# Expert layers in a jax-style model kernel: units ordered by slot half, fetched rows added on VectorE, seven products whose result nobody reads

## The chip, the cores and the metric

The kernel is one program on 1 core of a Trainium2 chip. It runs a small hybrid model of eight layers in one launch. The metric is the device time of one execution in microseconds (us). TensorE (PE) multiplies and transposes, VectorE (DVE), ScalarE (ACT) and GpSimd (POOL) work on tiles, and SyncE (SP) issues most DMAs. PSUM is the memory that TensorE writes to, in eight banks `ps[0]` to `ps[7]`.

## The reference, cut to what matters

Layers 2 and 4 are the same mixture of experts, with the same weights, on different activations. A token (there are 2048, of 128 features) is sent to its two best experts of eight. An expert takes at most 320 tokens per rank, a token beyond that is dropped, and what comes back is weighted and added to the residual.

```python
x = x + _L0_ffn_ref(_layernorm(x, axis=-1), L0_ffn_gate_w, L0_ffn_wi_gate, L0_ffn_wi_up, L0_ffn_wo)
...
        capacity = max(int(N / E * CAPACITY_FACTOR), 1)
...
        for k in range(TOP_K):
            eid = top_k_idx[:, k]
            ew = top_k_probs[:, k]
...
            disp = jnp.zeros((E, capacity, D), x_flat.dtype).at[eid, pos_c].add(jnp.where(valid[:, None], x_flat, 0.0))
            gate = jax.nn.silu(jnp.einsum('ecd,efd->ecf', disp, wi_gate))
            up = jnp.einsum('ecd,efd->ecf', disp, wi_up)
            expert_out = jnp.einsum('ecf,edf->ecd', gate * up, wo)
            tok_out = expert_out[eid, pos_c]
            out = out + jnp.where(valid[:, None], ew[:, None] * tok_out, 0.0)
```

All arithmetic is in float32. Layer 3 (the class `Flow`) is an attention with running sums, and layer 5 (`TimeMix`) a recurrence; they follow the two expert layers.

## The kernel before, in words

Every engine has its own program, written by hand in the order in which it runs. A layer is a class with one method per engine (`pe`, `act`, `dve`, `pool`, `sp`). `mark(name)` makes an instruction raise the engine's semaphore, and `wait_ge(*L.dve(name, 0))` waits for it. Before a layer begins, every engine waits until all engines have finished the layer before it (`before.finished(e)`).

`Experts` has five stretches.

- The router: logits, the two best experts, and the place of each token in an expert's list. `HOLD` is 640 slots per expert, in `PIECES` = 5 pieces of 128 rows. POOL then gathers the rows of an expert with five indirect DMAs (`gather`), three experts ahead.
- Rows to columns: `rows_to_columns(x)` transposes the five pieces of expert `x` on PE into `ps[4]` (three pieces, the first half, 384 columns) and `ps[5]` (two pieces, the second half, 256 columns). `x_in(x)` on ACT copies each half to SBUF.
- Units: a unit is `(f, h)`, block `f` of the four blocks of 128 inner features, and half `h` of the slots. For each unit PE makes the product with `expert_gate` and with `expert_up` (banks in pairs, by the unit's parity), ACT makes `silu` of the first, and DVE multiplies the two into `mid`. `UNITS` sets the order: `f` outside, `h` inside, so that units of 384 and of 256 columns alternate. The columns of expert `x + 1` are made after the seventh unit of expert `x`.
- Down: `down(x, i)` makes the four products of piece `i` with `expert_out`, once the last `mid` of its expert is there. The five pieces of an expert come behind units 1 to 5 of the next expert, those of the last expert behind its last unit. `rows_out` on DVE weights a piece, and POOL scatters it to the table `expert_rows` in DRAM with an indirect DMA. So `expert_rows` gets a row for each token and rank.
- Back: when all scatters have landed, SP issues eight DMAs of 256 KB (`fetch`, four stretches `bb` of 512 tokens, two ranks). For each `bb` PE adds a token's two rows and transposes them by multiplying with the identity, in four pairs of products that accumulate in `ps[bb]`. DVE adds `ps[bb]` to the residual `M.x[:, bb, :]`.

A float32 product shows as two MATMUL rows in the trace, a float32 transpose as one.

Of the kernel before, what the change touches and what calls it, by code (L numbers as in the profile page):

```python
# [7 lines left out]
ALU = mybir.AluOpType  # L8
# [6 lines left out]
B, T, C = 4, 512, 128  # L15
P = 128
NC = T // P
# [4 lines left out]
F, E = 512, 8  # L22
# [241 lines left out]


class Norm(Layer):

# [77 lines left out]
class Experts(Layer):  # L345
# [5 lines left out]
    HALVES = [(0, HOLD // P // 2 * P + P), (HOLD // P // 2 * P + P, HOLD)]  # L351
    UNITS = [(f, h) for f in range(NF) for h in range(2)]
    N = len(UNITS)
# [92 lines left out]
    def pe(self, e, M, L, b):  # L446
# [31 lines left out]

        def rows_to_columns(x):
            if x >= 1:  # L480
                e.wait_ge(*L.act(f"x_in{x - 1}_1", 0))
            for h, (lo, hi) in enumerate(self.HALVES):
                e.wait_ge(*L.counters[f"gather{x % self.IN}_{h}"](f"gather{x * PIECES + hi // P - 1}", 0))
                for s in range(lo, hi, P):
                    mm = e.transpose(M.ps[4 + h][:, s - lo:s - lo + P], self.rows_in[x % self.IN][:, s:s + P], M.k("ident"))
                if h == 0:
                    mm.then_inc(*L.pe.mark(f"x_half{x}"))
            mm.then_inc(*L.pe.mark(f"x_in{x}"))

        def down(x, i):  # L490

            at = x * PIECES + i
            e.wait_ge(*L.dve(f"mid{x}_{self.N - 1}", 0))
            if at >= 2:
                e.wait_ge(*L.dve(f"rows_out{at - 2}", 0))
            for f in range(NF):
                mm = e.matmul(M.ps[6 + at % 2][:, 0:P], self.mid[x % 2][:, f, i * P:(i + 1) * P], M.expert_out[:, x, f, :],  # L497
                              start=(f == 0), stop=(f == NF - 1))
            mm.then_inc(*L.pe.mark(f"down{x}_{i}"))

        rows_to_columns(0)
        e.wait_ge(*L.dve("weight", 0))
        for x in range(E):
            for u, (f, h) in enumerate(self.UNITS):
# [11 lines left out]
                if x >= 1 and u >= 1 and u - 1 < PIECES:  # L516
                    down(x - 1, u - 1)
                if u == self.N - 2 and x + 1 < E:
                    rows_to_columns(x + 1)
        for i in range(PIECES):  # L520
            down(E - 1, i)
        for bb in range(B):
            e.wait_ge(*L.counters[f"fetch{bb}"].end())
            if bb < 2:
# [3 lines left out]
            for c in range(NC):  # L528
                for k in range(TOP):
                    mm = e.matmul(M.ps[bb][:, c * P:(c + 1) * P], self.fetched[k][:, bb * NC + c, :], M.k("ident"), start=(k == 0), stop=(k == TOP - 1))  # L530
            mm.then_inc(*L.pe.mark(f"back{bb}"))

    def act(self, e, M, L, b):
# [5 lines left out]

        def x_in(x):  # L540
            if x >= 2:
                e.wait_ge(*L.pe(f"up{(x - 1) * self.N - 1}", 0))
            for h, (lo, hi) in enumerate(self.HALVES):
                e.wait_ge(*L.pe((f"x_half{x}", f"x_in{x}")[h], 0))
                e.activation(self.x_in[x % 2][:, lo:hi], M.ps[4 + h][:, 0:hi - lo], ACT.Copy).then_inc(*L.act.mark(f"x_in{x}_{h}"))  # L545

        x_in(0)
        for x in range(E):
            for u, (f, h) in enumerate(self.UNITS):
# [3 lines left out]
                if g >= 3:  # L553
                    e.wait_ge(*L.dve(f"mid{(g - 3) // self.N}_{(g - 3) % self.N}", 0))
                e.activation(self.silu[g % 3][:, 0:hi - lo], M.ps[g % 2][:, 0:hi - lo], ACT.Silu).then_inc(*L.act.mark(f"silu{g}"))  # L555
                if u == self.N - 2 and x + 1 < E:
                    x_in(x + 1)

    def dve(self, e, M, L, b):
# [79 lines left out]
        for i in range(PIECES):  # L639
            rows_out(E - 1, i)  # L640

        for bb in range(B):
            e.wait_ge(*L.pe(f"back{bb}", 0))
            e.tensor_tensor(M.x[:, bb, :], M.x[:, bb, :], M.ps[bb][:, :], ALU.add).then_inc(*L.dve.mark(f"residual{bb}"))


# [2324 lines left out]
```

## Time and profile before

| | |
|---|---|
| median of 3 runs | 1422.96 us |
| the three runs | 1410.39, 1422.96, 1423.35 us |
| profiled execution, own time | 1411.61 us |
| its span, first to last instruction | 1409.8 us |
| mean granted TensorE clock, as a share of 2.4 GHz | 0.802 |
| PE busy | 1147.4 us (81%) |
| DVE, ACT, POOL busy | 673.4, 463.6, 501.5 us |

Busy time is what an engine's instructions took, and what it didn't spend waiting; the chain of waits is the work that ended last at each point, followed back from the end. Times in the trace count from the start of the span. The granted clock is 1.00 (2.4 GHz) or 0.50 (1.2 GHz) at any moment, and a value between is a window in which it changed. Layer 2's experts are at 430 to 561 us, layer 4's at 868 to 999 us.

### The profile page before, as it was taken

The numbers are of one execution on the slowest core, as the hardware profiler recorded it, in microseconds if no ns is written. First come the engines' busy times: TensorE is split into PE (matmuls) and PEld (weight loads), VectorE is DVE, ScalarE is ACT, GpSimd is POOL, SyncE is SP. The second block draws the span as 40 slices with busy tenths as digits, with TensorE's granted clock in tenths as the row PEclk, the third lists the DMA queues.
The fourth block names the chain that finished last, engine by engine and source line by source line (L and its number), as shares of the span: only waits on it lengthen the run. The fifth ranks groups of instructions, "written<-read, shape, count | busy, mean of one in ns | idle before, by whom it ended". The sixth has DMA issues, their size and how long they took to land. (4 is left out here: it accounts for less than half of the span.)

```text
span 1409.8 us, 19442 instructions
## 1 busy us (share of the span) xinstructions
PE 1147.4 (81%) x7160; PEld 824.2 (58%) x7160; DVE 673.4 (48%) x1783; ACT 463.6 (33%) x1196; POOL 501.5 (36%) x589
## 2 busy tenths in 40 slices
PE   6989998987879997667887669998875788777686
PEld 3647575655577886544443358886423666555574
DVE  1476767665152332367676252333275344354334
ACT  1275756667203231212221111231222422332332
POOL 1386776857234762022334124575100001300100
PEclk9899999999558999667878756999695576787578
DMA  9300000000011112124343011111200000011000
GB/s 369 127 1 2 1 1 1 1 1 1 1 36 32 50 46 79 38 60 97 81 114 89 0 30 28 38 50 39 58 0 0 8 8 1 1 32 32 1 16 30
DMA packets 35501, 56.46 MB, mean 40 GB/s; under 512 B 4560, under 2 KB 22992, under 8 KB 34256
## 3 DMA queue, kind: packets, MB, share of 16 engines
q1 hardware_dynamic: 29968, 43.68, 10.5%
q0 software_dynamic: 5440, 11.54, 3.0%
q8 instruction: 58, 0.95, 0.3%
q14 instruction: 35, 0.29, 0.1%
HBM read 24.80 MB, written 13.63 MB: 27 GB/s over the span
## 5 line engine op out<-in xcount | busy, mean ns | idle before, releaser
L441 POOL DMA_INDIRECT expert_rows<-wide,slot_index x80 | 78.0, 975 | 77.9 <-DVE wide L623 63.3
L510 PE MATMUL bank<-big,expert_gate 128*128 128x384 f32 (+1 forms) x256 | 92.1, 442 | 0.5 <-ACT big L545 0.5
L429 POOL DMA_INDIRECT big<-h_tokens,slot_index x80 | 76.5, 956 | 41.7 <-issue 23.8
L514 PE MATMUL bank<-big,expert_up 128*128 128x384 f32 (+1 forms) x256 | 91.0, 438 | 0.0
L497 PEld LDWEIGHTS bank<-expert_out,tiles 128*128 128x128 f32 x640 | 82.6, 192 | 11.5 <-DVE tiles L635 1.9
L635 DVE TENSOR_TENSOR tiles<-h,bank 128x256 f32<-128x256 f32 (+1 forms) x86 | 41.8, 486 | 91.4 <-PE bank L514 48.9
L497 PE MATMUL bank<-expert_out,tiles 128*128 128x128 f32 x640 | 83.2, 275 | 1.1 <-DVE tiles L635 1.1
L1984 PE MATMUL bank<-consts,wide 128*128 128x128 f32 x320 | 58.3, 301 | 31.2 <-DVE wide L2405 16.5
L1984 PEld LDWEIGHTS bank<-consts,wide 128*128 128x128 f32 x320 | 38.0, 150 | 61.7 <-DVE wide L2405 30.8
L2235 ACT ACTIVATE wide<-wide,small 128x512 f32<-128x512 f32 (+3 forms) x128 | 71.0, 555 | 1.6 <-DVE small L2380 1.5
L555 ACT ACTIVATE h<-bank 128x256 f32<-128x256 f32 (+1 forms) x86 | 37.6, 437 | 90.1 <-PE bank L510 90.1
L938 POOL TENSOR_TENSOR big<-tiles,wide 128x512 f32<-128x512 f32 x32 | 46.2, 1454 | 56.7 <-DVE big L1061 46.7
L2321 POOL TENSOR_TENSOR wide<-wide,small 128x512 f32<-128x512 f32 (+3 forms) x64 | 46.1, 720 | 55.8 <-DVE small L2398 48.8
L2380 DVE CUSTOM_DVE_ANT_0 wide<-bank,consts 128x512 f32<-128x512 f32 (+3 forms) x128 | 61.9, 483 | 0.0
L514 PEld LDWEIGHTS bank<-big,expert_up 128*128 128x128 f32 x256 | 49.4, 193 | 21.0 <-issue 1.2
L819 PE MATMUL bank<-big,wide 128*128 128x512 f32 x64 | 44.5, 785 | 20.9 <-DVE big L1057 20.8
L1586 POOL TENSOR_TENSOR small<-small,consts 128x4 f32<-128x4 f32 x8 | 8.1, 1007 | 150.1 <-DVE small L1741 150.1
L2011 PE MATMUL bank<-tiles,wide 64*128 64x512 f32 (+3 forms) x256 | 55.8, 514 | 1.5 <-DVE small L2478 1.1
L2241 ACT ACTIVATE big<-big,small 128x193 f32<-128x193 f32 (+1 forms) x128 | 55.6, 434 | 0.0
L1997 PE MATMUL bank<-wide,tiles 128*64 128x128 f32 x640 | 53.6, 301 | 0.0
L2386 DVE CUSTOM_DVE_ANT_0 big<-bank,consts,small 128x192 f32<-128x192 f32 (+1 forms) x128 | 48.8, 381 | 4.9 <-PE bank L2011 4.3
L2324 POOL TENSOR_TENSOR wide<-wide,small 128x512 f32<-128x512 f32 (+3 forms) x64 | 49.6, 774 | 0.0
(514 smaller groups left out, 2642.7 us busy)
## 6 DMA issues: line engine op xcount, KB each, us to landing
wide<-tiles SPq DMA_DIRECT2D x32, 256.0 KB, 3.2
wide<-wide SPq DMA_DIRECT2D x32, 256.0 KB, 3.4
expert_rows<-consts SPq DMA_DIRECT2D x2, 2048.0 KB, 18.2
wide<-expert_rows SPq DMA_DIRECT2D x16, 256.0 KB, 4.7
params<-in_params SPq DMA_DIRECT2D x1, 2192.0 KB, 15.2
expert_gate<-in_wi_gate SPq DMA_DIRECT2D x1, 2048.0 KB, 16.7
expert_up<-in_wi_up SPq DMA_DIRECT2D x1, 2048.0 KB, 15.2
expert_out<-in_wo SPq DMA_DIRECT2D x1, 2048.0 KB, 19.5
```

What stands on the lines that cost most here:

```text
L429: e.indirect_dma_start(self.rows_in[x % self.IN][:, i * P:(i + 1) * P], None, M.D["h_tokens"], bass.IndirectOffsetOnAxis(self.gather_i[:, ...
L441: e.indirect_dma_start(self.buffer(M, e), bass.IndirectOffsetOnAxis(self.scatter_i[:, at:at + 1], 0), self.rows_out[x % self.OUT][:, i * P ...
L497: mm = e.matmul(M.ps[6 + at % 2][:, 0:P], self.mid[x % 2][:, f, i * P:(i + 1) * P], M.expert_out[:, x, f, :], start=(f == 0), stop=(f == N ...
L510: e.matmul(M.ps[g % 2][:, 0:hi - lo], M.expert_gate[:, x, f * P:(f + 1) * P], self.x_in[x % 2][:, lo:hi], start=True, stop=True)\
L514: e.matmul(M.ps[2 + g % 2][:, 0:hi - lo], M.expert_up[:, x, f * P:(f + 1) * P], self.x_in[x % 2][:, lo:hi], start=True, stop=True)\
L1984: mm = e.transpose(M.ps[self.turned_bank(g, o)][:, lo + j * P:lo + (j + 1) * P], self.prob[g % self.RING][o][:, j * P:(j + 1) * P], M.k("i ...
L1997: mm = e.matmul(M.ps[6][64 * o:64 * o + 64, cols], self.v[b % 3][:, j, :], self.prob_t[g % 2][:, o, j, :], start=(j == 0), stop=(j == c), ...
L2011: mm = e.matmul(M.ps[(2 * g + o) % 3][:, 0:(c + 1) * P], self.q[b % 2][m][rows, c * P:(c + 1) * P], self.k[b % 2][rows, 0:(c + 1) * P], st ...
L2235: e.activation(pr, pr, ACT.Exp, bias=st[:, 2 * o:2 * o + 1], scale=-1.0, accum_out=st[:, 4 + 2 * o:5 + 2 * o]).then_inc(*L.act.mark(f"exp{ ...
L2241: e.activation(self.band[g % 3][:, o, W - bw:W + 1], self.raw[g % 4][:, o, W - bw:W + 1], ACT.Exp, bias=st[:, 1 + 2 * o:2 + 2 * o], scale= ...
L2324: e.tensor_tensor(pr[1][:, 0:wide], pr[1][:, 0:wide], st[:, 10:11].broadcast_to([P, wide]), ALU.mult).then_inc(*L.pool.mark(f"scaled{g}o"))
L2380: e.tensor_tensor_reduce(self.prob[g % self.RING][o][:, 0:wide], M.ps[(2 * g + o) % 3][:, 0:wide], M.k("later")[:, T - wide:T], 1.0, -3.0 ...
```

## The change

`UNITS` gets the half outside: the four units of 384 columns come first, then the four of 256. With that, pieces 0 to 2 of an expert need only the fourth `mid`. The first expert's second half is transposed and copied behind its fourth unit and no longer ahead of its first. In the last expert `down` of pieces 0 and 1 stands behind units 6 and 7. After the last `down` PE makes seven products of 512 columns from constants into `ps[4]` (`keep_busy`). DVE adds the two fetched rows of a token in SBUF (`summed`), and PE transposes the sum, four transposes for each `bb`. On DVE the sums of `bb` 0, 1 and 2 stand ahead of the first residual addition, and the fourth stands behind it.

```diff
@@ -263,6 +263,11 @@
         return {"pe": self.pe, "act": self.act, "dve": self.dve, "pool": self.pool, "sp": self.sp}
 
 
+def keep_busy(e, M, bank, *cols):
+    for n in cols:
+        e.matmul(M.ps[bank][:, 0:n], M.k("ident"), M.k("ones")[:, 0:n], start=True, stop=True)
+
+
 class Norm(Layer):
 
 
@@ -349,7 +354,7 @@
     lanes = ("h_store",) + tuple(f"gather{j}_{h}" for j in range(3) for h in range(2)) + tuple(f"scatter{j}" for j in range(3)) + tuple(f"fetch{b}" for b in range(B))
 
     HALVES = [(0, HOLD // P // 2 * P + P), (HOLD // P // 2 * P + P, HOLD)]
-    UNITS = [(f, h) for f in range(NF) for h in range(2)]
+    UNITS = [(f, h) for h in range(2) for f in range(NF)]
     N = len(UNITS)
     PAIRS = TOP * CHUNKS
     COLS = E * PIECES
@@ -476,21 +481,20 @@
             mm = e.matmul(M.ps[7][:, 0:self.COLS], self.in_part[:, i, :], self.weighted[:, k, c, :], start=(i == 0), stop=(i == self.PAIRS - 1))
         mm.then_inc(*L.pe.mark("weights"))
 
-        def rows_to_columns(x):
+        def rows_to_columns(x, *halves):
             if x >= 1:
                 e.wait_ge(*L.act(f"x_in{x - 1}_1", 0))
-            for h, (lo, hi) in enumerate(self.HALVES):
+            for h in halves:
+                lo, hi = self.HALVES[h]
                 e.wait_ge(*L.counters[f"gather{x % self.IN}_{h}"](f"gather{x * PIECES + hi // P - 1}", 0))
                 for s in range(lo, hi, P):
                     mm = e.transpose(M.ps[4 + h][:, s - lo:s - lo + P], self.rows_in[x % self.IN][:, s:s + P], M.k("ident"))
-                if h == 0:
-                    mm.then_inc(*L.pe.mark(f"x_half{x}"))
-            mm.then_inc(*L.pe.mark(f"x_in{x}"))
+                mm.then_inc(*L.pe.mark((f"x_half{x}", f"x_in{x}")[h]))
 
         def down(x, i):
 
             at = x * PIECES + i
-            e.wait_ge(*L.dve(f"mid{x}_{self.N - 1}", 0))
+            e.wait_ge(*L.dve(f"mid{x}_{(NF if self.half(i) == 0 else self.N) - 1}", 0))
             if at >= 2:
                 e.wait_ge(*L.dve(f"rows_out{at - 2}", 0))
             for f in range(NF):
@@ -498,7 +502,7 @@
                               start=(f == 0), stop=(f == NF - 1))
             mm.then_inc(*L.pe.mark(f"down{x}_{i}"))
 
-        rows_to_columns(0)
+        rows_to_columns(0, 0)
         e.wait_ge(*L.dve("weight", 0))
         for x in range(E):
             for u, (f, h) in enumerate(self.UNITS):
@@ -515,19 +519,23 @@
                     .then_inc(*L.pe.mark(f"up{g}"))
                 if x >= 1 and u >= 1 and u - 1 < PIECES:
                     down(x - 1, u - 1)
+                if x == 0 and u == NF - 1:
+                    rows_to_columns(0, 1)
                 if u == self.N - 2 and x + 1 < E:
-                    rows_to_columns(x + 1)
-        for i in range(PIECES):
+                    rows_to_columns(x + 1, 0, 1)
+                if x == E - 1 and u >= PIECES + 1:
+                    down(x, u - PIECES - 1)
+        for i in range(self.N - PIECES - 1, PIECES):
             down(E - 1, i)
+        keep_busy(e, M, 4, *[T] * 7)
         for bb in range(B):
-            e.wait_ge(*L.counters[f"fetch{bb}"].end())
+            e.wait_ge(*L.dve(f"summed{bb}", 0))
             if bb < 2:
                 e.wait_ge(*L.act(f"silu{self.N * E - 2 + bb}", 0))
             else:
                 e.wait_ge(*L.dve(f"mid{E - 1}_{self.N - 4 + bb}", 0))
             for c in range(NC):
-                for k in range(TOP):
-                    mm = e.matmul(M.ps[bb][:, c * P:(c + 1) * P], self.fetched[k][:, bb * NC + c, :], M.k("ident"), start=(k == 0), stop=(k == TOP - 1))
+                mm = e.transpose(M.ps[bb][:, c * P:(c + 1) * P], self.fetched[0][:, bb * NC + c, :], M.k("ident"))
             mm.then_inc(*L.pe.mark(f"back{bb}"))
 
     def act(self, e, M, L, b):
@@ -537,14 +545,15 @@
         e.wait_ge(*L.dve("gap", 0))
         e.activation(self.e2, self.w1, ACT.Exp).then_inc(*L.act.mark("e2"))
 
-        def x_in(x):
+        def x_in(x, *halves):
             if x >= 2:
                 e.wait_ge(*L.pe(f"up{(x - 1) * self.N - 1}", 0))
-            for h, (lo, hi) in enumerate(self.HALVES):
+            for h in halves:
+                lo, hi = self.HALVES[h]
                 e.wait_ge(*L.pe((f"x_half{x}", f"x_in{x}")[h], 0))
                 e.activation(self.x_in[x % 2][:, lo:hi], M.ps[4 + h][:, 0:hi - lo], ACT.Copy).then_inc(*L.act.mark(f"x_in{x}_{h}"))
 
-        x_in(0)
+        x_in(0, 0)
         for x in range(E):
             for u, (f, h) in enumerate(self.UNITS):
                 lo, hi = self.HALVES[h]
@@ -553,8 +562,10 @@
                 if g >= 3:
                     e.wait_ge(*L.dve(f"mid{(g - 3) // self.N}_{(g - 3) % self.N}", 0))
                 e.activation(self.silu[g % 3][:, 0:hi - lo], M.ps[g % 2][:, 0:hi - lo], ACT.Silu).then_inc(*L.act.mark(f"silu{g}"))
+                if x == 0 and u == NF - 1:
+                    x_in(0, 1)
                 if u == self.N - 2 and x + 1 < E:
-                    x_in(x + 1)
+                    x_in(x + 1, 0, 1)
 
     def dve(self, e, M, L, b):
         wide = lambda a: a.unsqueeze(2).broadcast_to([P, CHUNKS, E])
@@ -639,9 +650,18 @@
         for i in range(PIECES):
             rows_out(E - 1, i)
 
+        def summed(bb):
+            first, second = (self.fetched[k][:, bb * NC:(bb + 1) * NC, :] for k in range(TOP))
+            e.wait_ge(*L.counters[f"fetch{bb}"].end())
+            e.tensor_tensor(first, first, second, ALU.add).then_inc(*L.dve.mark(f"summed{bb}"))
+
+        for bb in range(3):
+            summed(bb)
         for bb in range(B):
             e.wait_ge(*L.pe(f"back{bb}", 0))
             e.tensor_tensor(M.x[:, bb, :], M.x[:, bb, :], M.ps[bb][:, :], ALU.add).then_inc(*L.dve.mark(f"residual{bb}"))
+            if bb == 0:
+                summed(3)
 
 
 class Flow(Layer):
```

PE at the start of the expert stretch, the end of the router (L476, in the changed kernel L481) and the first units; L485 or L491 are the transposes to columns, L510/L514 the gate and up products, in the changed kernel L514/L518. Before:

```order
L476 MATMUL bank7<-wide 128x40 x32
L485 MATMUL bank4<-consts,big 128x128 x3
L485 MATMUL bank5<-consts,big 128x128 x2
L510 MATMUL bank0<-big,expert_gate 128x384
L514 MATMUL bank2<-big,expert_up 128x384
L510 MATMUL bank1<-big,expert_gate 128x256
L514 MATMUL bank3<-big,expert_up 128x256
```

The same place in the changed kernel:

```order
L481 MATMUL bank7<-wide 128x40 x32
L491 MATMUL bank4<-consts,big 128x128 x3
L514 MATMUL bank0<-big,expert_gate 128x384
L518 MATMUL bank2<-big,expert_up 128x384
L514 MATMUL bank1<-big,expert_gate 128x384
L518 MATMUL bank3<-big,expert_up 128x384
L514 MATMUL bank0<-big,expert_gate 128x384
L518 MATMUL bank2<-big,expert_up 128x384
L514 MATMUL bank1<-big,expert_gate 128x384
L518 MATMUL bank3<-big,expert_up 128x384
L491 MATMUL bank5<-consts,big 128x128 x2
L514 MATMUL bank0<-big,expert_gate 128x256
```

The two transposes of the second half have moved behind four units of 384 columns.

PE at the end of the expert stretch and the start of layer 3; L497 or L501 are the down products, L530 or L538 the way back, L715 or L735 the first product of layer 3. Before:

```order
L497 MATMUL bank<-expert_out,tiles 128x128 x4
L510 MATMUL bank<-big,expert_gate 128x384
L514 MATMUL bank<-big,expert_up 128x384
L510 MATMUL bank<-big,expert_gate 128x256
L514 MATMUL bank<-big,expert_up 128x256
L497 MATMUL bank<-expert_out,tiles 128x128 x20
L530 MATMUL bank<-consts,wide 128x128 x32
L715 MATMUL bank<-x,consts 128x512
```

The same place in the changed kernel (L268 is `keep_busy`):

```order
L501 MATMUL bank<-expert_out,tiles 128x128 x4
L514 MATMUL bank<-big,expert_gate 128x256
L518 MATMUL bank<-big,expert_up 128x256
L501 MATMUL bank<-expert_out,tiles 128x128 x4
L514 MATMUL bank<-big,expert_gate 128x256
L518 MATMUL bank<-big,expert_up 128x256
L501 MATMUL bank<-expert_out,tiles 128x128 x16
L268 MATMUL bank<-consts 128x512 x7
L538 MATMUL bank<-consts,wide 128x128 x16
L735 MATMUL bank<-x,consts 128x512
```

Two of the last expert's five pieces have moved ahead, and 32 products (two MATMUL rows each) have become 16 transposes behind seven unread products.

DVE at the same place; L635 or L646 writes `mid`, L623 or L634 weights a piece, L644 or L662 adds to the residual. Before:

```order
L635 TENSOR_TENSOR tiles<-xc,bank 128x384
L623 TENSOR_SCALAR wide<-bank,small 128x128
L635 TENSOR_TENSOR tiles<-h,bank 128x256
L623 TENSOR_SCALAR wide<-bank,small 128x128 x5
L644 TENSOR_TENSOR x<-x,bank 128x512 x4
L972 TENSOR_SCALAR small<-bank 128x4
```

The same place in the changed kernel (L656 is `summed`):

```order
L646 TENSOR_TENSOR tiles<-h,bank 128x256
L634 TENSOR_SCALAR wide<-bank,small 128x128 x5
L656 TENSOR_TENSOR wide<-wide 128x512 x3
L662 TENSOR_TENSOR x<-x,bank 128x512
L656 TENSOR_TENSOR wide<-wide 128x512
L662 TENSOR_TENSOR x<-x,bank 128x512 x3
L992 TENSOR_SCALAR small<-bank 128x4
```

Four additions have come in, three ahead of the first residual and one behind it.

## Rows read from the trace of the kernel before

**Rows 1.** Windows, five experts of layer 2: engines' busy us (instructions), clock, DMA.

```profile
456.60:524.70 68.10, 68.10 (x386) 55.23 (x385) 26.12 (x65) 20.75 (x51) 48.30 (x51) 1.00 0.18 49
```

**Rows 2.** Timeline, layer 2's first columns, then expert 1's: start, us, engine, line.

```profile
430.40 1.31 PE L485 MATMUL bank<-consts,big 128*128 128x128 f32 x5
...
431.32 0.81 ACT L545 ACTIVATE big<-bank 128x384 f32<-128x384 f32 x2 [37.83 <-PE bank L485]
...
431.95 1.62 PE L510 MATMUL bank<-big,expert_gate 128*128 128x384 f32 x2 [0.25 <-ACT big L545]
...
441.56 0.71 PE L485 MATMUL bank<-consts,big 128*128 128x128 f32 x5
...
442.08 0.77 ACT L545 ACTIVATE big<-bank 128x384 f32<-128x384 f32 x2 [0.48 <-PE bank L485]
```

**Rows 3.** Timeline, layer 2's last expert, fetches and layer 3's start.

```profile
535.66 0.81 PE L510 MATMUL bank<-big,expert_gate 128*128 128x384 f32 x2
...
536.95 0.59 PE L510 MATMUL bank<-big,expert_gate 128*128 128x256 f32 x2
...
538.07 0.42 DVE L635 TENSOR_TENSOR tiles<-h,bank 128x256 f32<-128x256 f32 x1
...
539.75 0.35 DVE L623 TENSOR_SCALAR wide<-bank,small 128x128 f32<-128x128 f32 x1 [1.25 <-PE bank L497]
540.37 0.97 POOL L441 DMA_INDIRECT expert_rows<-wide,slot_index  x1 [1.10 <-DVE wide L623]
...
541.64 0.97 POOL L441 DMA_INDIRECT expert_rows<-wide,slot_index  x1 [0.31 <-issue]
...
551.62 9.02 PE L530 MATMUL bank<-consts,wide 128*128 128x128 f32 x64 [8.34 <-DMA wide<-expert_rows]
...
560.67 0.69 DVE L644 TENSOR_TENSOR x<-x,bank 128x512 f32<-128x512 f32 x1 [1.10 <-PE bank L530]
...
561.72 1.10 PE L715 MATMUL bank<-x,consts 128*128 128x512 f32 x2 [1.08 <-DVE x L644]
```

**Rows 4.** Tile wide, layers 2 and 4: eight fetches, first to last start.

```profile
L411 SPq DMA_DIRECT2D wide<-expert_rows x8: 359/508/937, 547.8 to 551.9; - x8
...
L411 SPq DMA_DIRECT2D wide<-expert_rows x8: 360/508/1186, 985.2 to 989.8; - x8
```

**Rows 5.** DMA issues, last fetch of layer 2 (layer 4 alike): us to landing.

```profile
wide<-expert_rows SPq DMA_DIRECT2D x1, 256.0 KB, 5.5
```

**Rows 6.** Timeline of VectorE: two adds of 128x512 in a row, layer 3.

```profile
587.89 0.69 DVE L1003 TENSOR_TENSOR tiles<-tiles 128x512 f32<-128x512 f32 x1
588.50 0.68 DVE L1004 TENSOR_TENSOR tiles<-tiles 128x512 f32<-128x512 f32 x1
```

**Rows 7.** Chain of waits, layer 4's last residual and layer 5's head.

```profile
997.86 0.70 DVE x L644
...
1003.21 1.03 POOL small L1203
```

**Rows 8.** Windows of 1 us: engines as in rows 1, clock.

```profile
548.00:549.00 1.00, 0.00 (x0) 0.00 (x0) 0.00 (x0) 0.00 (x0) 0.00 (x0) 0.59 0.07 23
555.00:556.00 1.00, 1.00 (x10) 1.00 (x10) 0.68 (x1) 0.00 (x0) 0.00 (x0) 0.99 1.16 284
568.00:569.00 1.00, 0.32 (x3) 0.07 (x1) 0.65 (x1) 0.00 (x0) 0.00 (x0) 0.83 0.00 0
829.00:830.00 1.00, 1.00 (x6) 1.00 (x6) 0.90 (x4) 0.72 (x2) 0.00 (x0) 0.50 0.21 61
831.00:832.00 1.00, 0.86 (x2) 0.66 (x3) 0.26 (x2) 0.98 (x2) 0.00 (x0) 0.75 1.01 283
```

**Rows 9.** Timeline of layer 3: loads of L696 at either clock, one projection.

```profile
565.22 0.97 PEld L696 LDWEIGHTS bank<-consts,h 128*128 128x128 f32 x8
...
569.10 2.08 PE L724 MATMUL bank<-hs,params 128*128 128x512 f32 x2 [0.78 <-DVE hs L975]
...
592.67 1.83 PEld L696 LDWEIGHTS bank<-consts,h 128*128 128x128 f32 x8
```

## The prediction

> **What bounds the kernel now.** I read the windows over the expert layers first. In each row the engines stand as PE, its weight loads, VectorE, ScalarE and GpSimd. In 68.1 us over five experts PE is busy for 68.1 us at the full clock, while VectorE, ScalarE and GpSimd are at 26, 21 and 48 us [rows 1]. An expert therefore costs 13.6 us of TensorE columns, in whatever order the units stand: each unit keeps its columns, and the eight units and five `down` of an expert are the same work before and after. Inside the stretch the new order can only add a wait or not. What can move is its two ends.
>
> At the start PE doesn't wait for the rows of the second half, though its order says so. The five transposes run from 430.40, ScalarE begins its copies at 431.32, when the first half is there, and PE starts the first product at 431.95 after 0.25 us of waiting for that copy [rows 2]. The last two transposes lie in the shadow of the first copy.
>
> At the end I followed the timeline and the chain of waits. VectorE's last `mid` runs at 538.07 and the first piece is weighted at 539.75. Then GpSimd scatters five pieces one after the other, each 0.97 us and 0.3 us of issue, 1.27 us apart, from 540.37 on. PE waits 8.34 us for the fetched rows, starts the way back at 551.62, spends 9.02 us on it, and the last residual addition runs from 560.67 to 561.36 [rows 3]. The last of eight fetches is issued at 551.9 in layer 2 and at 989.8 in layer 4 [rows 4] and lands 5.5 us later [rows 5], so at 557.4 and 995.3. The layers end 4.0 us and, with the last residual at 997.86 for 0.70 us [rows 7], 3.3 us behind that. Together 7.3 us is all that a faster way back could take out, unless the fetches come earlier.
>
> **Units by halves, steady part.** Nothing, by rows 1. The cover of an expert change is the same: the transposes of the next expert stand behind the seventh unit, and the eighth, of 256 columns in both orders, hides the copy. VectorE has 26 of 68 us to do, so that pairs of short units with a `down` between them don't make it late. If a wait came up here it would be paid at each of seven changes per layer; I leave that to the range.
>
> **The first expert, a loss.** The first product still waits for the same first copy, so the start gains nothing. The second half's two transposes and its copy now stand behind the fourth unit, where nothing hides them: unit five needs that copy. At the full clock five transposes issue in about 0.55 us (0.71 us as shown, less the pipeline's tail), so two take 0.2 us; the copy starts about 0.2 us after its transposes, the two copies of an expert take 0.77 us together, of which the smaller is 0.35, and PE starts about 0.2 us after a copy [rows 2]. That is 0.95 us, between 0.6 and 1.0, paid once per layer: **+1.9 us** for both (1.2 to 2.0).
>
> **`down` of the last expert, moved ahead.** A unit of 384 columns takes 1.29 us (535.66 to 536.95), one of 256 two thirds, 0.86 us. Before unit seven one more wide and one fewer narrow unit stand now, so it starts 0.43 us later, at 536.1. With two units of 0.86 and one `down` of 0.9 us (eight MATMUL rows) ahead, the last `up` ends at 538.7 and not at 537.8, VectorE writes `mid` until about 539.4, and weights the first piece at 539.45, for 539.75 before [rows 3]. The scatters start 0.3 us earlier. That PE ends its five `down` some 0.8 us sooner buys no more, because GpSimd's 1.27 us per scatter sets the rest, and the fetches wait for the last of them. The gain is **0.3 us per layer**.
>
> **The way back, a gain cut short by VectorE.** PE's 64 MATMUL rows become 16, and they can run as each stretch lands. But the sums are VectorE's. Two additions of this shape in a row start 0.61 us apart and take 0.69 us [rows 6]; with a wait between them I allow up to 0.72 us. By the time the fourth stretch lands, three sums and one residual are done. Behind it stand, on VectorE alone, the fourth sum and three residuals: three starts of 0.61 to 0.72 us and a last 0.69 us, 2.5 to 2.85 us. The fourth stretch's transposes, about 1.1 us at the low clock (1.31 us for five, [rows 2]), lie beside the two residuals ahead of theirs. Layer 2 would end at 557.1 + 2.5 to 2.85 = 559.6 to 559.95, for 561.36; layer 4 at 995.0 + 2.5 to 2.85 = 997.5 to 997.85, for 998.56. With the 0.3 us in it this is a gain of 1.4 to 1.75 and 0.7 to 1.05 us, together **-2.4 us** (2.1 to 2.8).
>
> **The seven products.** Their 512 columns take, from 1.29 us for two products of 384, 0.86 us each, 6 us in all, from about 542.3 to 548.4. The first sum can't be ready before 552, so they delay nothing. If the clock were low they would take 12 us and end at 554; then the first two stretches' transposes would come late, still ahead of the last. What they do for the clock is the open part. Before, the clock is high through the way back's end: PE ran dense there for 9 us, and it rose in the microsecond from 555 on [rows 8]. Layer 3 so started at the high clock. In the idle time ahead it had fallen within 548 to 549 [rows 8], some 5 us after the last `down`. In layer 3 it fell within 568 to 569, about 2.5 us after the eight loads that end at 566.2 [rows 8, 9], with a third of each microsecond between still busy. The seven products end 11 us ahead of layer 3, and what follows are 16 transposes in four short bursts. I expect the clock to be low when layers 3 and 5 begin.
>
> **What a cold start costs.** Layer 3's head on PE runs from 561.72 [rows 3] to 566.2, 4.5 us without a gap, and the chain goes through it. Eight loads take 0.97 us at the high and 1.83 us at the low clock [rows 9], 1.89 times; all cold, the head takes **4.0 us** more. On the other side, the projection at 569.10 ran cold before, with 2.08 us for two rows [rows 9]; if the dense head releases the clock later than before, up to 1.5 us comes back. I take 1.3 us, the middle between 4.0 and -1.5, since the head is dense enough to raise the clock part of the way through. In layer 5 GpSimd works on parameters until its first statistics at 1003.21, 4.6 us after the last residual [rows 7], and covers a good part of PE's loss; I take 1.4 us, nearer to nothing than to layer 3's 4.0, and hold 0 to 4.0.
>
> A transpose that doesn't count as work would settle the clock. At 829 to 830 PE does transposes alone, at the low clock, and the clock rises in 831 to 832 [rows 8], so dense ones count here as products do. The Trainium skill says otherwise (TensorE: Matmul & The Clock Gate, Part 4: PE-mode transpose): the full clock doesn't engage for transposes, since they aren't counted as the engine being busy. The trace disagrees; by that sentence both heads would be cold for certain, the third rival below.
>
> **Sum.** 1411.61 + 1.9 - 2.4 + 1.3 + 1.4 = 1413.8 us for the profiled execution. That one lies 11.4 us under the median, with the lowest run; two runs of three lie at 1423. The difference of +2.2 us carried to the median gives **1425 us**. One execution of the same program differs from another by up to 13 us, so 1% is about what a measurement can tell from no change.
>
> **Rivals.**
> 1. *The clock holds*, or comes back at once: the seven products and the bursts suffice and neither head pays. For it: they are 6 us of dense work. Against it: the falls of rows 8. It gives 1423 + 1.9 - 2.4 = 1422.5, or 1421 with the 1.5 us recovered. Chance 0.2.
> 2. *The way back disappears behind the fetches*: the layer ends when the last stretch lands, 7.3 us less, 1423 + 1.9 - 7.3 - 0.6 = 1417, the scatters' 0.6 us included. It needs VectorE's four instructions behind the landing to cost nothing; rows 6 speak against it. Chance 0.1.
> 3. *Both heads cold to their end*, slower than before: layers 3 and 5 pay 4.0 us each, 1423 + 1.9 - 2.4 + 8.0 = 1430.5. It outweighs the gain as soon as the two heads lose more than 0.5 us together. For it: the quiet 11 us. Against it in layer 5: GpSimd's cover. Chance 0.2.
> 4. *The spread of the runs* decides: the median of the changed kernel's runs falls beside the lowest run of before, 1410.4 + 2.2 = 1412.6. Chance 0.1.
>
> **How the numbers follow.** My case, a small net loss, has 0.4 and 1425. The range goes from the lowest run with the best sum (1410.4 + 1.2 - 2.8 - 1.5 = 1407) to the highest with both heads cold (1423.4 + 2.0 - 2.1 + 8.0 = 1431), and so holds all rivals; for a wait at the expert changes I add 1 us on each side: 1406 to 1432. Every case lies within 1% of 1423 but the lowest part of the fourth; I give 0.07 to faster by over 1%, 0.08 to slower by over 1% (the third rival and a wait of 0.4 us at each of 14 changes, or the runs' spread), 0.85 to neither.
>
> **What would show it.** After: PE full in the five experts, 13.6 us each; an idle stretch of some 0.7 us on PE behind the first expert's fourth unit, released by ScalarE's copy; five scatters 1.27 us apart that start 0.3 us earlier; on VectorE, behind the last landing, a sum and three residuals without a gap; the granted clock at 0.50 where layers 3 and 5 begin, and their heads longer. I would be wrong if PE had new waits in the middle of the experts, if the fetches landed at other times, or if layers far behind changed their clock and so moved the end by more than the two expert layers.

## The result and the profile after

The changed kernel takes 1420.18 us (median of 20 runs, 1403.27 to 1434.65), the kernel before 1410.37 us (median of 20 runs, 1393.06 to 1423.35). The ratio is 1.0068, 95% interval 1.0040 to 1.0096: some 10 us slower, within the 1% named ahead. Ratios here compare only runs within 1.5% of each kernel's lowest, which can leave few of them (four and five of twelve in two versions below), so the means of all runs stand beside them: 1419.7 and 1411.9 us, 7.8 us apart (interval 2.9 to 12.7). The profiled execution of the changed kernel has a span of 1419.1 us and a time of 1420.87, for 1409.8 and 1411.61 before. Of the 9.3 us between these two, 7.1 came about in the last layer, which has no part in the change, while layer 6, which has none either, was 11.35 us shorter; so the stretches have to be read one by one.

The windows of the changed kernel (columns as in [rows 1]): five experts; three single microseconds; layer 3's head, from its first product to its first projection; layers 3 and 5 from first to last product; five stretches in layer 5; layer 6 from first to last product.

```profile
458.50:526.60 68.10, 68.10 (x387) 55.26 (x386) 26.04 (x66) 20.76 (x50) 48.24 (x51) 1.00 0.18 49
557.00:558.00 1.00, 0.09 (x1) 0.09 (x2) 0.69 (x1) 0.00 (x0) 0.00 (x0) 0.54 1.09 315
563.00:564.00 1.00, 0.58 (x1) 0.50 (x2) 0.06 (x1) 0.00 (x0) 0.00 (x0) 0.50 0.00 0
567.00:568.00 1.00, 1.00 (x10) 1.00 (x9) 0.00 (x0) 0.44 (x1) 0.00 (x0) 0.84 0.00 0
563.42:573.15 9.73, 7.56 (x38) 6.04 (x38) 1.05 (x5) 3.13 (x5) 1.04 (x1) 0.68 0.01 2
563.42:826.24 262.82, 194.86 (x624) 116.29 (x624) 138.41 (x190) 58.25 (x98) 63.10 (x48) 0.73 0.27 64
1006.32:1084.92 78.60, 59.66 (x112) 23.09 (x112) 42.63 (x56) 15.63 (x27) 7.83 (x10) 0.63 0.00 0
...
1021.00:1029.00 8.00, 8.00 (x9) 2.00 (x8) 0.00 (x0) 1.19 (x2) 0.00 (x0) 0.50 0.00 1
1029.00:1037.00 8.00, 8.00 (x9) 2.17 (x8) 7.05 (x6) 1.68 (x3) 0.00 (x0) 0.50 0.00 0
1037.00:1045.00 8.00, 8.00 (x15) 3.10 (x14) 1.92 (x3) 0.60 (x1) 0.00 (x0) 0.50 0.00 0
1051.00:1052.00 1.00, 1.00 (x3) 0.26 (x1) 0.97 (x3) 0.83 (x2) 0.00 (x0) 0.50 0.00 0
1052.00:1053.00 1.00, 1.00 (x3) 0.29 (x2) 1.00 (x1) 0.25 (x1) 0.00 (x0) 1.00 0.00 0
1085.86:1187.13 101.27, 78.78 (x524) 61.84 (x524) 43.04 (x127) 35.92 (x82) 8.68 (x12) 0.75 0.02 6
```

The same windows of the kernel before: layer 3's head, layers 3, 5 and 6.

```profile
561.72:569.10 7.38, 5.22 (x39) 4.41 (x39) 1.05 (x5) 3.03 (x5) 1.04 (x1) 0.97 0.00 0
561.72:819.14 257.42, 190.01 (x624) 114.80 (x624) 141.01 (x190) 58.18 (x98) 65.16 (x48) 0.74 0.28 66
998.90:1068.99 70.09, 48.85 (x112) 18.38 (x112) 42.62 (x56) 15.42 (x27) 7.81 (x10) 0.77 0.00 0
1069.93:1182.55 112.62, 89.85 (x524) 70.65 (x524) 43.09 (x127) 35.99 (x82) 8.69 (x12) 0.65 0.02 5
```

The experts stand as in [rows 1], PE full for 68.10 us. The stretches behind the expert layers don't: layer 3's head takes 9.73 us for 7.38, at a mean clock of 0.68 for 0.97, and layer 5 takes 78.60 for 70.09, at 0.63 for 0.77. Before, layer 5 also had a stretch at the low clock, from 1005.6 to 1022.6; after, it is low from 997.4 to 1052.0. In layer 6 it is the other way round: 101.27 us after, at 0.75, for 112.62 before, at 0.65. Layers 5 and 6 together take 180.81 us after and 183.65 before, so that in this profile what layer 5 lost is back by the end of layer 6.

The timeline of layer 2's start, which answers to [rows 2]: transposes, copies and the first products of each half.

```profile
432.25 0.88 PE L491 MATMUL bank<-consts,big 128*128 128x128 f32 x3
433.17 0.49 ACT L554 ACTIVATE big<-bank 128x384 f32<-128x384 f32 x1 [37.84 <-PE bank L491]
433.80 1.62 PE L514 MATMUL bank<-big,expert_gate 128*128 128x384 f32 x2 [0.67 <-ACT big L554]
...
440.92 0.38 PE L491 MATMUL bank<-consts,big 128*128 128x128 f32 x2
...
441.34 0.38 ACT L554 ACTIVATE big<-bank 128x256 f32<-128x256 f32 x1 [0.37 <-PE bank L491]
...
441.78 0.70 PE L514 MATMUL bank<-big,expert_gate 128*128 128x256 f32 x2 [0.47 <-ACT big L554]
```

From 440.92 to 441.78, 0.86 us, PE does nothing but two transposes and then waits for ScalarE's copy. That is the bubble foreseen at 0.95 us.

The timeline of layer 2's end, which answers to [rows 3].

```profile
542.84 0.97 POOL L446 DMA_INDIRECT expert_rows<-wide,slot_index  x1 [0.79 <-DVE wide L634]
...
545.46 6.18 PE L268 MATMUL bank<-consts 128*128 128x512 f32 x14
...
547.94 0.97 POOL L446 DMA_INDIRECT expert_rows<-wide,slot_index  x1 [0.30 <-issue]
...
554.92 0.66 PE L538 MATMUL bank<-consts,wide 128*128 128x128 f32 x4 [3.28 <-DVE wide L656]
557.91 1.12 PE L538 MATMUL bank<-consts,wide 128*128 128x128 f32 x4 [2.34 <-DVE wide L656]
...
560.47 0.69 DVE L656 TENSOR_TENSOR wide<-wide 128x512 f32<-128x512 f32 x1 [0.26 <-DMA wide<-expert_rows]
561.08 1.98 DVE L662 TENSOR_TENSOR x<-x,bank 128x512 f32<-128x512 f32 x3
563.42 2.05 PE L735 MATMUL bank<-x,consts 128*128 128x512 f32 x2 [1.08 <-DVE x L662]
```

Behind the last landing VectorE does one sum and three residuals without a gap, 560.47 to 563.06, 2.59 us. The seven products (14 records) end at 551.64. The first of four bursts of transposes, at 554.92, still runs at the high clock (0.66 us); in 557 to 558 the clock falls, and the other bursts take 1.11 to 1.12 us. Layer 3 begins low, 0.50 in 563 to 564.

### The profile page after: what moved, and what is told of

The parts are those of the page before. It is cut to its first block and busy times, and to the rows that moved or that the text cites. A ratio compares the mean times of both kernels' runs of the same rounds, so it can differ in the third digit from the quotient of the medians.

```text
span 1419.1 us, 19314 instructions
## 1 busy us (share of the span) xinstructions
PE 1158.7 (82%) x7092; PEld 815.2 (57%) x7092; DVE 676.3 (48%) x1791; ACT 464.0 (33%) x1196; POOL 498.7 (35%) x589
## 5 line engine op out<-in xcount | busy, mean ns | idle before, releaser
L514 PE MATMUL bank<-big,expert_gate 128*128 128x384 f32 (+1 forms) x256 | 93.2, 447 | 2.3 <-ACT big L554 2.3
L518 PE MATMUL bank<-big,expert_up 128*128 128x384 f32 (+1 forms) x256 | 91.4, 439 | 0.0
L501 PEld LDWEIGHTS bank<-expert_out,tiles 128*128 128x128 f32 x640 | 83.3, 192 | 13.1 <-DVE wide L634 0.4
L646 DVE TENSOR_TENSOR tiles<-h,bank 128x256 f32<-128x256 f32 (+1 forms) x86 | 41.8, 486 | 95.7 <-PE bank L518 52.1
L501 PE MATMUL bank<-expert_out,tiles 128*128 128x128 f32 x640 | 83.9, 275 | 0.1
L518 PEld LDWEIGHTS bank<-big,expert_up 128*128 128x128 f32 x256 | 49.8, 194 | 21.4 <-issue 2.4
L1606 POOL TENSOR_TENSOR small<-small,consts 128x4 f32<-128x4 f32 x8 | 8.1, 1006 | 150.4 <-DVE small L1761 150.4
```

What stands on the lines that cost most here:

```text
L514: e.matmul(M.ps[g % 2][:, 0:hi - lo], M.expert_gate[:, x, f * P:(f + 1) * P], self.x_in[x % 2][:, lo:hi], start=True, stop=True)\
L518: e.matmul(M.ps[2 + g % 2][:, 0:hi - lo], M.expert_up[:, x, f * P:(f + 1) * P], self.x_in[x % 2][:, lo:hi], start=True, stop=True)\
```

## The experiments

Theory A: the loss is that layers 3 and 5 now begin at the low clock, because the short way back, with waits between its bursts, no longer keeps TensorE busy. Theory B: it is the order of the units inside the expert layers. Theory C: nothing but which clock phases the executions happened to fall into. Products whose result nobody reads are written to a bank that is overwritten later; they change no output. Each profile gives two stretches: layer 3's head (7.38 us before) and layer 5 (70.09 us before), as above. An expert layer is counted from its first to its last product (178.47 and 177.60 us before). Differences of means are over all runs of a series.

**Units alone.** The changed kernel with the way back of before: `summed` and the seven products out.

```diff
-        keep_busy(e, M, 4, *[T] * 7)
-            e.wait_ge(*L.dve(f"summed{bb}", 0))
+            e.wait_ge(*L.counters[f"fetch{bb}"].end())
-                mm = e.transpose(M.ps[bb][...], self.fetched[0][...], M.k("ident"))
+                for k in range(TOP):
+                    mm = e.matmul(M.ps[bb][...], self.fetched[k][...], M.k("ident"), ...)
```

> The changed kernel with the way back of before (products with both fetched rows on TensorE, no sums on VectorE, no unread products): the new order of the units alone. Theory A (the loss comes from TensorE starting layers 3 and 5 at the low clock, because the short way back no longer warms it): the way back runs 9 us dense again, layers 3 and 5 start at the high clock and take about what they took before (257 and 70 us from first to last product), the two expert layers lose 0.95 us each at the first expert's second half and win 0.3 each at the scatters, so 1.3 us in all, ratio to before 1.001 (0.998 to 1.004). Rival B (the order of the units costs it, inside the expert layers): ratio 1.007, expert layers longer by 4 to 5 us each. Rival C (nothing but the spread of clock phases over later layers): any ratio between 0.997 and 1.007, with no pattern in layers 3 and 5.

Measured: ratio 0.9998 (0.9955 to 1.0041), median 1415.89 us for 1410.27 of the kernel before in the same series; the means differ by 0.7 us (-5.2 to 6.6). The head begins high, 7.84 us; layer 5 takes 70.15; the expert layers 180.50 and 180.54, some 2.0 and 2.9 us more than before where 0.65 each was expected: beside the bubble, the old way back takes 10.36 us in layer 2, for 9.02 in [rows 3]. The total shows no loss.

**Way back alone.** The kernel before with the sums, the 16 transposes and the seven products; its units as they were.

```diff
+        keep_busy(e, M, 4, *[T] * 7)
-            e.wait_ge(*L.counters[f"fetch{bb}"].end())
+            e.wait_ge(*L.dve(f"summed{bb}", 0))
...
+        for bb in range(3):
+            summed(bb)
...
```

> The kernel before with the new way back alone: sums on VectorE, transposes, seven unread products, units in the old order. Theory A: all of the loss is here; layers 3 and 5 start at the low clock, and their first to last products take longer, by some 3 to 8 us each, while the two expert layers get about 1.1 and 0.4 us shorter; ratio 1.005 to 1.007. Rival B: ratio 0.998 to 1.000. Rival C: no pattern.

Measured: 1.0062 (1.0019 to 1.0104), median 1424.02; the means differ by 9.2 us (2.9 to 15.5). Its windows, head and layer 5:

```profile
554.74:564.87 10.13, 7.97 (x38) 6.45 (x38) 1.05 (x5) 3.13 (x5) 1.04 (x1) 0.67 0.01 2
992.76:1063.55 70.79, 50.46 (x112) 19.28 (x112) 42.60 (x56) 15.60 (x27) 7.83 (x10) 0.74 0.00 0
```

The loss of the whole change is there without the units' order, and with it the cold head: B falls. The 3 to 8 us more that were expected in each of layers 3 and 5 as a whole did not come: layer 3 takes 258.63 us from first to last product, for 257.42 and 260.78 in two profiles of the kernel before, and in layer 5 the clock rose after some 4 us, and the layer lost 0.7 us and not 8.5.

**TensorE held busy.** The changed kernel with ten products ahead and one or two behind each burst.

```diff
-        keep_busy(e, M, 4, *[T] * 7)
+        keep_busy(e, M, 4, *[T] * 10)
...
             mm.then_inc(*L.pe.mark(f"back{bb}"))
+            keep_busy(e, M, 4, *[T] * (2, 1, 1, 2)[bb])
```

> The changed kernel with ten unread products instead of seven ahead of the way back, and two, one, one and two more behind the transposes of the four stretches, so that TensorE stays dense until the layer's end. Theory A: the granted clock is 1.00 from the last down product to the start of layers 3 and 5, both heads run at the high clock as they did before (layer 3's first product to its eight loads 4.5 us, for 6.5 in the changed kernel), and the ratio to before falls from 1.007 to 1.000 (0.997 to 1.003). Rival B: 1.007. Rival C: no pattern; 0.997 to 1.007.

Measured: 0.9923 (0.9866 to 0.9981), median 1414.22. The ratio lies below the range expected, but the mean of all 12 equals that of the kernel before, 1412.3 us, with an interval of some 6 us either way. The windows, a microsecond ahead of layer 3, its head, and layer 5:

```profile
560.00:561.00 1.00, 1.00 (x4) 0.49 (x3) 0.00 (x0) 0.00 (x0) 0.00 (x0) 1.00 0.00 0
560.42:568.24 7.82, 5.65 (x40) 4.69 (x39) 1.05 (x5) 3.03 (x5) 1.04 (x1) 0.78 0.00 0
1004.40:1075.55 71.15, 49.89 (x113) 19.48 (x112) 42.53 (x56) 15.30 (x27) 7.80 (x10) 0.74 0.00 0
```

Its timeline, a burst with the products behind it, and the last products:

```profile
556.63 0.66 PE L538 MATMUL bank<-consts,wide 128*128 128x128 f32 x4 [0.29 <-DVE wide L657]
...
557.12 1.03 PE L268 MATMUL bank<-consts 128*128 128x512 f32 x2
...
558.70 1.88 PE L268 MATMUL bank<-consts 128*128 128x512 f32 x4
```

PE now waits 0.42 us at most ahead of a burst, for up to 3.28, all four bursts take 0.66 us, the microsecond ahead of layer 3 is at 1.00, and its head is back at 7.82 us. The last products lie beside the residuals; layer 3 begins 0.47 us behind the last of these, for 0.36. This supports A for layer 3's head and for the total: the same way back without the cold start loses nothing that can be seen, and its mean is 9.1 us under that of the way back alone (0.8 to 17.5). It doesn't for layer 5, which also begins at the high clock and takes 71.15 us, no less than the 70.79 of the way back alone.

**Without the products.** The changed kernel without its seven products (that line out).

> The changed kernel without its seven unread products. Theory A: the clock falls some 5 us after the last down product, as in the kernel before, the transposes are at the low clock and hidden behind VectorE's sums, layers 3 and 5 begin at the low clock as with the products; the same time as the changed kernel, ratio to before 1.004 to 1.010. If the seven products are worth something, this is slower than the changed kernel by 2 us or more. Rival B: 1.007 too. Rival C: no pattern.

Measured: 1.0018 (0.9982 to 1.0054), a ratio below the range expected, median 1415.58; the means differ by 4.8 us (0.2 to 9.5). Head 10.02 us and cold, layer 5 78.73, like the changed kernel. The seven products, which end some 12 us ahead of layer 3, buy nothing that can be measured.

**Held in layer 4 alone.** The held version's products only where the next layer is layer 5, seven in layer 2.

```diff
+        held = M.experts[1] is self
+        keep_busy(e, M, 4, *[T] * (10 if held else 7))
...
+            keep_busy(e, M, 4, *[T] * ((2, 1, 1, 2)[bb] if held else 0))
```

> The unread products of the held kernel only in layer 4, ahead of layer 5; in layer 2 it is the changed kernel. Theory A, as the first four runs left it (a cold start costs layer 3 some 2 us in its head, and can cost layer 5 some 8 us, because there the clock then stays low for most of the layer): layer 3's head from its first product to its first projection is 9.7 to 10.1 us, as in the changed kernel, layer 5 takes 70 to 71 us from first to last product, for 78.6, and the ratio to before is about 1.001 (0.997 to 1.005). Rival C (layer 5's 78 us is chance, whatever the clock at its start): 78 us as likely as 70.

Measured: 1.0125 (1.0061 to 1.0188), median of 6 runs 1418.34 for 1408.32; the means differ by 9.1 us (1.7 to 16.4). The cold head came as expected, 9.69 us. Layer 5 began high and took 64.60 us, less than the 70 to 71 expected, and the total came out far above its range. What the profile gains in layer 5 is not in the runs' times, and this total, no better than the changed kernel's though one cold head is gone, stays unexplained and speaks against A.

**Held, first expert whole.** As held, and the first expert's columns transposed and copied at once, as before the change.

```diff
-        rows_to_columns(0, 0)
+        rows_to_columns(0, 0, 1)
...
-                if x == 0 and u == NF - 1:
-                    rows_to_columns(0, 1)
...
-        x_in(0, 0)
+        x_in(0, 0, 1)
...
```

> The held kernel with both halves of the first expert's columns made at the start again, as before; the order of the units, the sums and the held clock stay. Theory A: the two expert layers lose 0.9 us each against the held kernel's, to 176.5 and 177.0 us or so, both heads start at the high clock, layer 5 takes 70 to 71 us; against before a ratio of 0.998 (0.994 to 1.002). Rival C: no pattern.

Measured: median of 6 runs 1414.89, 1389.10 to 1424.17, too wide for a ratio. The expert layers take 176.22 and 176.19 us, the shortest of all, 2.3 and 1.4 under the kernel before; the same expert code in the last version below takes 177.59 and 177.09. The head is 7.76, layer 5 71.15.

**Both kernels again**, unchanged, and the changed one a third time, each for one more profile.

> The changed kernel once more, for its profile. Theory A: layers 3 and 5 start at the low clock again, layer 3's head 9.7 to 10.1 us; layer 5 takes 78 to 79 us where the clock doesn't rise in its first 10 us, 70 to 71 where it does. Rival C: layer 5's time goes with nothing.

> The kernel before once more, for its profile. Theory A: both layers start at the high clock, layer 3's head 7.4 to 7.8 us, layer 5 takes 70 to 71 us. Rival C: layer 5 as likely at 78 us.

> The changed kernel a third time, for its profile. Theory A: layer 3's head 9.4 to 10.1 us; layer 5 takes 78 to 79 us where the clock doesn't rise in its first 10 us, 70 to 71 us where it does. Rival C: no such tie.

Measured: changed 1411.86 and 1420.24 us, before 1419.53. The changed kernel's second profile, head, layer 5, and the microsecond in which the clock rose there:

```profile
561.81:571.21 9.40, 7.24 (x38) 5.72 (x38) 1.05 (x5) 3.13 (x5) 1.04 (x1) 0.68 0.01 2
1001.77:1072.58 70.81, 50.46 (x112) 19.29 (x112) 42.60 (x56) 15.60 (x27) 7.83 (x10) 0.74 0.00 0
1005.00:1006.00 1.00, 1.00 (x8) 0.68 (x6) 0.00 (x0) 0.47 (x1) 1.00 (x2) 0.83 0.00 0
```

The third has 9.95 and 70.96; the kernel before repeats 7.38 and 70.09 to the hundredth. So the cold head comes each time, and layer 5's loss is now 8.5, now 0.7 or 0.9. The same two profiles of before, in the last layer (its first to its last product), show one place where the spread of runs arises. First profile:

```profile
1299.49:1404.04 104.55, 81.26 (x524) 63.16 (x524) 42.99 (x127) 35.92 (x82) 8.60 (x12) 0.72 0.02 6
```

Second profile:

```profile
1300.29:1411.95 111.66, 88.40 (x524) 69.65 (x524) 43.13 (x127) 35.92 (x82) 8.59 (x12) 0.68 0.02 5
```

One and the same program, 7.1 us apart, with 0.72 and 0.68 of the clock. Over all 14 profiles this layer takes from 103.6 to 115.9 us, in no order of kernels, and layer 6 takes 101.3 to 101.9 us in four of them and 111.0 to 114.9 in ten. That much of theory C holds: it makes the spread, as large as the whole effect, but it doesn't make the heads.

**Three products in layer 5's head.** While PE waits for layer 5's statistics, two unread products, then one: in the kernel before, in the changed one, and in the held version with the first expert whole.

```diff
             mm.then_inc(*L.pe.mark(f"var{i}"))
+            if i < 2:
+                keep_busy(e, M, 7, *[T] * (2 - i))
```

> The kernel before with three unread products in the head of layer 5: two while TensorE waits for the first statistics, one while it waits for the second. The expert layers are those of before. Theory A (layer 5's time hangs on the clock of its first 25 us): the clock no longer falls some 7 us into layer 5, its dense products of that stretch run at 2.4 GHz, and layer 5 takes 61 to 65 us from first to last product, for 70.1; the ratio is 0.995 (0.991 to 1.000). Rival C: layer 5 stays at 70 to 71 us, or moves with no pattern, ratio 1.000.

> The changed kernel with the same three unread products in the head of layer 5, which it still enters at the low clock. Theory A: the products fill the head, so the clock rises in the first 12 us or so of layer 5 in every execution; layer 5 takes 64 to 71 us and never 78; layer 3's head stays at 9.4 to 10.1 us; ratio to before 0.999 to 1.003. Rival C: layer 5 at 70 or 78 us as before, ratio 1.006.

> The held kernel with the first expert's columns made whole at the start (176.2 us in each expert layer, for 178.5 and 177.6 before), and the three unread products in the head of layer 5. Theory A: layers 3 and 5 start at the high clock and keep it through layer 5's head; layer 5 takes 61 to 65 us; against before 3.7 us come from the expert layers and 5 to 9 us from layer 5, ratio 0.992 (0.987 to 0.997). Rival C: ratio 0.997.

Measured, beside 1413.25 us of before: 1407.53, ratio 0.9989 (0.9937 to 1.0041); 1412.12, 1.0060 (1.0010 to 1.0110); and 1403.95, 0.9989 (0.9943 to 1.0035). Layer 5 in the kernel before with them:

```profile
1001.02:1063.27 62.25, 44.46 (x118) 16.67 (x118) 42.53 (x56) 15.41 (x27) 7.80 (x10) 0.88 0.00 0
```

In the changed kernel with them:

```profile
1000.64:1065.69 65.05, 47.33 (x118) 18.33 (x118) 42.54 (x56) 15.64 (x27) 7.83 (x10) 0.81 0.00 0
```

Layer 5 falls from 70.09 to 62.25 us in the one. In the other, where the clock starts low and rises 4 us in, it takes 65.05, for 70.8 to 78.6 without them; the third has 64.76, for 71.15 in the held one. The 6 to 8 us that the profiles save in the layer are not in the ratios, and the second and third ratio lie above the ranges expected; the means, 4.0 us under before, 3.5 above it and 6.7 under it, each with an interval of some 6 us either way, are too uncertain to show or to exclude them. The third kernel has the lowest median of all, 9.3 us under before. The interval of its means (1.3 to 12.2 us lower) leaves out 0, that of its ratio includes 1; with the two at odds it isn't shown to beat before.

## Why the prediction was right, and where its sizes were off

A difference of under 1% was forecast and came, and 1420.18 us lies in the range. The absolute time came out well in part by luck: it started from a median of 1423 for before, which 20 runs put at 1410.37, while the difference, forecast at +2.2 us, is 7.8 us by the means and 9.8 by the medians.

- *Steady part, nothing:* as foreseen, 68.10 us in five experts.
- *First expert, +0.95 us per layer:* 0.86. With the first expert whole, the held version's expert layers fall from 177.38 and 178.19 us by 1.2 and 2.0.
- *Scatters, 0.3 us earlier:* counted from the layer's first transpose, the first of the last five starts at 110.59 us, for 109.97 before [rows 3]; without the bubble's 0.86 that is 0.24 us earlier.
- *The way back, 2.5 to 2.85 us behind the last landing, by VectorE:* 2.59. Rival 2, in which these cost nothing, fell. The gain was smaller than the 2.4 us foreseen: the way back alone shortens the two layers by 1.1 and 0.4 us, to 177.36 and 177.19.
- *The expert layers together, -0.5 us:* 178.33 and 177.92, together 0.2 us longer than before; the second and third profiles give +1.1 and +0.2. Gain and loss about cancel, since the bubble and the gain both came out smaller than foreseen.
- *The seven products delay nothing and don't hold the clock:* both as said. They end at 551.64 for 548.4 foreseen, as the layer began 1.85 us later than in [rows 2] and the bubble came on top; the clock fell some 5.5 us behind them. Rival 1, the clock holds, fell in every profile of this way back without products between its bursts.
- ***What a cold start costs* is the term that was mis-sized.** Layer 3 got 1.3 us, between -1.5 and 4.0; the three profiles give 2.35, 2.02 and 2.57. I had set against the loss that the dense head lets the clock rise, and that a projection which ran cold before might be won back. It does rise, in 567 to 568 (0.84), some 4 us into the head. But the first projection comes some 10 us in, at the low clock again (0.50 in 573 to 574), and gains nothing: the low start is paid in full until the clock has risen. Layer 5 got 1.4 us, held between 0 and 4.0 because GpSimd covers its head; the three profiles give 8.5, 0.7 and 0.9. Where the clock rises within some 4 us, the small loss fits that cover. Where it doesn't, the loss is no longer one of the head: PE has no idle time from 1021 to 1045 (the windows of 8 us above) and runs at half speed until 1052. The bound of 4.0 was taken from a head and should have been taken from the layer. Rival 3, both heads cold to their end, had the mechanism and still held the loss to 8.0 in all, where one profile has 10.9.

By stretches, the mean of the three changed profiles is 2.3 us in layer 3's head and 3.4 in layer 5, with 0.5 in the expert layers: some 6 us, inside the interval of the difference of means. Whole layers don't bear this sum out. From first to last product layer 3 takes 262.82, 259.07 and 263.14 us in the three changed profiles and 257.42 and 260.78 in the two of before, but 256.83 to 258.63 in the four other versions that begin it at the low clock and 263.15 in the held one, which begins it at the high clock. Layers 5 and 6 together take 180.81, 182.81 and 183.53 us in the changed kernel and 183.65 and 185.96 in the one before: the 3.4 us of layer 5 are gone by the end of layer 6.

That the way back carries the loss is shown by the runs of either half alone. That layer 3's head is lengthened by the low clock is shown by every cold profile and by the held one, where the head came back. That these heads make the loss of the runs is argued and not shown. For it: the held version lies 9.1 us under the way back alone, and the granted clock listed for each run is 0.795 in the mean of the changed kernel's 20 and 0.803 in that of 75 runs of before in the later series, which fits a loss through the clock. Against it: the held-in-layer-4 version is 1.25% slower with a short layer 5, the changed kernel with head products 0.6% slower with a layer 5 of 65 us, and the whole layers above. Either each profile is one draw out of a wide lot, or the changed end of the expert layers shifts the clock in layers behind; the runs don't tell which.

## What to carry to other kernels

Work removed from TensorE ahead of a wait can send the next layer off at the low clock, and that can cost more there than was saved here: look at the granted clock in the first microsecond behind the change, and take the bound of a cold start from the whole stretch that PE bounds behind it, not from the head alone. Then follow the clock on through the layers behind before adding the loss up: here 8.5 us lost in one layer came with 11.35 us less in the next. If unread products are to hold the clock, put them into the gaps between the short bursts, up to the start of the next layer; a block that ends 12 us ahead bought nothing that could be measured. And where the layers behind vary by 12 us on their own, take several profiles of both kernels and compare stretches, since one of each shows mostly the spread.

## What the runs showed of the hardware

- TensorE stayed at the low clock from 997.4 to 1052.0 us in the changed kernel, though PE was busy throughout from 1021 to 1045 (the three windows of 8 us in the first fence). In two other profiles of the same kernel the clock rose some 4 us into the layer, after the same instructions (0.83 in 1005 to 1006 of the second profile). The kernel before has such a stretch in layer 5 too, PE busy throughout from 1012 to 1022 at 0.50. The Trainium skill (TensorE: Matmul & The Clock Gate, Part 1: What's actually happening) has the clock's throttle released by activity. By that alone a full stretch of 24 us at 0.50 shouldn't occur; the trace disagrees, and no run here shows what else decided.
- Which way it falls there is worth up to 7.8 us in one layer with identical instructions (78.60 and 70.81 us in two profiles of the changed kernel). Of five profiles that begin layer 5 at the low clock without products in its head, two stayed low (78.60, 78.73 us) and three rose (70.79, 70.81, 70.96). With three unread products in the head's waits the layer takes 62.25, 65.05 and 64.76 us in three versions, one profile each; of six starts at the high clock without them, five took 70.09 to 71.15 us and one 64.60.
- Four float32 transposes take 0.66 us at the high clock and 1.11 to 1.12 at the low one. Four such bursts with waits of 0.43 to 3.28 us ahead of them did not keep the high clock, which fell in 557 to 558; with one or two products of 512 columns behind each burst it held (1.00 in 560 to 561 of the held version).
